# Graph attention on one core: the order of VectorE's clamp and joined Mish product

### What does this kernel compute?

```python
sent = einsum('ed,dhk->ehk', nodes[senders], Wi) + bi
recv = einsum('ed,dhk->ehk', nodes[receivers], Wj) + bj
x = mish(sent + recv)                      # x * tanh(softplus(x))
logits = einsum('ehk,k->eh', x, a_w) + a_b
maxs = segment_max(logits, receivers)
unnorm = exp(logits - maxs[receivers])
weights = unnorm / segment_sum(unnorm, receivers)[receivers]
out = segment_sum(sent * weights[:, :, None], receivers)
result = layernorm(nodes + out)
```

### What does the change do?

In each VectorE slot the clamp of the slot's own group (waiting for its e^z) is issued ahead of the joined Mish product of the group behind it and of the two small steps of the normalisation that stood between them. The other engines' programs stay as they are.

```diff
@@ def slot(i, g) of VectorE
                     par, cols = g % 2, width(g) * P
                     before, third, fourth, coming = i.shift(-1), i.shift(-3), i.shift(-4), i.shift(3)
 
+                    if i.exists:
+                        dve.wait_ge(exp_done, i.count(GROUPS, g + 1))
+                        dve.tensor_scalar(e_buf[:, par, :, 0:cols], e_buf[:, par, :, 0:cols], E_MAX, None,
+                                          ALU.min).then_inc(cut_done, 1)
+
                     j, h = behind(i, g, 1)
                     if j.exists:
                         mish(j, h, 1 - par)
...
                         refine_a(fourth.count(1))
                     if g == 0 and fourth.exists:
                         refine_b(fourth.count(1))
-
-                    if i.exists:
-                        dve.wait_ge(exp_done, i.count(GROUPS, g + 1))
-                        dve.tensor_scalar(e_buf[:, par, :, 0:cols], e_buf[:, par, :, 0:cols], E_MAX, None,
-                                          ALU.min).then_inc(cut_done, 1)
 
                     if g == 1 and third.exists:
```

### What did one profiled run look like?

One profiled execution on the slowest core, in us unless ns is written; L12 is line 12 of the kernel. 1 busy time (PEld: TensorE's weight loads), 2 busy tenths in 40 slices (PEclk: granted clock), 3 DMA queues, 4 the chain that ended last, 5 costly groups with the idle time before them and its releaser, 6 DMA issues.

```text
span 2433.3 us, 59390 instructions
## 1 busy us (share of the span) xinstructions
PE 2318.4 (95%) x17807; PEld 1753.9 (72%) x17807; DVE 2107.7 (87%) x5175; ACT 2029.1 (83%) x2980; POOL 1717.2 (71%) x1829
## 2 busy tenths in 40 slices
PE   3997799999999999999999999999999999999997
PEld 2775577777777777777777777777777777777775
DVE  4776589988899989998999888889998999899987
ACT  1333899999999999999999999999999999999994
POOL 3555777777777777777777777777777777777770
PEclk8998899999999999999999999999999999999999
DMA  6787444444444444444444444444444444444440
GB/s 188 271 290 247 131 128 130 130 129 128 128 127 125 123 126 125 125 122 126 124 125 123 126 124 124 124 125 125 124 124 125 126 124 124 125 126 124 135 119 20
DMA packets 167463, 329.27 MB, mean 135 GB/s; under 512 B 46332, under 2 KB 92002, under 8 KB 167379
## 3 DMA queue, kind: packets, MB, share of 16 engines
q0 software_dynamic: 90208, 252.28, 34.8%
q1 hardware_dynamic: 77202, 76.35, 10.7%
HBM read 273.42 MB, written 56.64 MB: 136 GB/s over the span
## 4 chain that ended last, share of the span: by engine, by line
ACT 42%; DVE 29%; issue 19%; PE 6%; DMA 2%; DVEq 1%; POOL 1%; POOLq 0%; SPq 0%; ACTq 0%
ACT e_buf L780 14%; ACT e_buf L789 14%; ACT e_buf L739 14%; DVE e_buf L1139 11%; DVE h_buf L1112 4%; DVE s_buf L1120 4%; PE z_ps L849 3%; DVE sel L1171 2%; DVE fwd L1177 2%; DVE top L1212 2%; DMA received_rows<-rhl 1%; PE pm L951 1%; DVE nt L1081 1%; DVE dl L1208 1%; DMA xt<-in_x_dram 1%
## 5 line engine op out<-in xcount | busy, mean ns | idle before, releaser
L658 POOL DMA_INDIRECT s_buf<-sent_rows,src_i x1605 | 1597.5, 995 | 548.9 <-issue 500.1
L951 PE MATMUL pm<-s_buf,sel 128*128 128x264 f32 x3210 | 795.1, 390 | 2.1 <-DVE y L1182 2.1
L1112 DVE SCALAR_TENSOR_TENSOR h_buf<-e_buf,z_ps 128x1024 f32<-128x1024 f32 (+1 forms) x428 | 494.1, 1155 | 224.1 <-ACT e_buf L739 217.3
L951 PEld LDWEIGHTS pm<-s_buf,sel 128*128 128x128 f32 x3210 | 583.8, 192 | 80.3 <-issue 3.1
L892 PE MATMUL z_ps<-selT,r_buf 128*128 128x512 f32 (+1 forms) x1712 | 586.4, 424 | 0.0
L780 ACT ACTIVATE e_buf<-e_buf 128x1024 f32<-128x1024 f32 (+1 forms) x428 | 430.7, 1006 | 180.2 <-DVE e_buf L1139 180.2
L889 PE MATMUL z_ps<-ident,s_buf 128*128 128x128 f32 x3210 | 500.7, 276 | 37.5 <-DVE h_buf L1112 17.4
L889 PEld LDWEIGHTS z_ps<-ident,s_buf 128*128 128x128 f32 x3210 | 386.4, 141 | 194.8 <-ACT selT L750 75.3
L1120 DVE TENSOR_TENSOR s_buf<-s_buf,pm 128x1024 f32<-128x1024 f32 (+1 forms) x428 | 486.8, 1137 | 0.2 <-ACT s_buf L769 0.2
L739 ACT ACTIVATE e_buf<-e_buf 128x1024 f32<-128x1024 f32 (+1 forms) x428 | 429.8, 1004 | 13.6
L789 ACT ACTIVATE e_buf<-e_buf 128x1024 f32<-128x1024 f32 (+1 forms) x428 | 430.6, 1006 | 10.3
(11 more groups left out here) (108 smaller groups left out, 1510.0 us busy)
## 6 DMA issues: line engine op xcount, KB each, us to landing
r_buf<-received_rows SPq DMA_DIRECT2D x107, 256.0 KB, 2.8
s_buf<-sent_rows,src_i POOLq DMA_INDIRECT x1605
received_rows<-rhl POOLq DMA_DIRECT2D x98, 256.0 KB, 3.3
x_buf<-in_x_dram SPq DMA_DIRECT2D x106, 128.0 KB, 2.1
out_dram<-y_buf SPq DMA_DIRECT2D x106, 128.0 KB
sent_rows<-sr POOLq DMA_DIRECT2D x98, 128.0 KB, 3.1
xt<-in_x_dram SPq DMA_DIRECT2D x97, 128.0 KB, 3.5
sel<-dst_padded POOLq DMA_DIRECT2D x3, 781.5 KB, 6.0
```

Source lines behind the costliest of these rows:

```text
L658: pool.indirect_dma_start(out=s_buf[:, k, t, 0:D], out_offset=None, in_=s_dram, in_offset=bass.IndirectOffsetOnAxis(ap=src_i[:, k, t:t + 1 ...
L951: last = pe.matmul(acc_ps, sel[:, j.buf, t, :], s_buf[:, j.buf, t, :], start=t == 0, stop=h == GROUPS - 1 and t + GROUPS >= TILES)
L1112: dve.scalar_tensor_tensor(h_buf[:, par, :, 0:w], e_buf[:, par, :, 0:w], 0.5, z_ps[:, par, :, 0:w], ALU.subtract, ALU.mult).then_inc(h_don ...
```

### How fast was the old version?

| what | value |
|---|---|
| time, median of 3 runs | 2434.49 us (2433.11 to 2437.27) |
| profiled execution, its own time | 2435.07 us |
| its span, first to last instruction | 2433.3 us |
| busy: TensorE matmul, VectorE, ScalarE, GpSimd | 2318.4 us (95%), 2107.7 (87%), 2029.1 (83%), 1717.2 (71%) |
| granted TensorE clock, mean | 0.987 |
| chain that ended last | ScalarE 42%, VectorE 29%, issue 19%, TensorE 6% |
| ScalarE idle ahead of the square (L780), released by the clamp (L1139) | 180.2 us over 428 groups |
| VectorE idle ahead of the joined product (L1112), released by ScalarE's L739 | 217.3 us over 428 groups |
| mean of the clamp (L1139), of the joined product (L1112), all widths | 663 ns, 1155 ns |

### What happened to the run time?

Change in run time: +0.91%.

The changed kernel took 2457.03 us (2455.26 to 2459.33), the kernel before 2434.49 us: 1.0091 times as long, 95% interval 1.0075 to 1.0107, 22.5 us slower. The span of the profiled execution is 2456.5 us, the granted clock 0.987 as before.

The account below looks back on a forecast made before the run. It took three engines to keep nearly the same pace in the edge loop, TensorE 95% busy. Terms +0.4 - 0.25 + 0.2, written as +0.33 us, times 107 windows gave +35 us: likeliest 2468 us, range 2425 to 2503.

Parts of the forecast that it names:

- The loops: Edge loop: VectorE's product and clamp release ScalarE's square, 0.42 us idle before each; TensorE's next z needs the product's PSUM half.
- The gain ahead of the three-tile z: Four-tile group ahead of a three-tile z: the step to the next exp was to get 0.25 us shorter.
- "Nothing gained" in a four-tile slot: Four-tile group: exp, product, z and next exp were to take about 5.2 us, what the trace had before.
- The loss at the three-tile slot: Three-tile group: product ends 2.6 us after the exp began, next exp after 4.8 instead of 4.43 us, 0.4 us lost.
- The turned differences: Group whose turned differences come from TensorE, 1.95 us behind z: ScalarE waits for them, slot grows 0.1 to 0.3 us.
- The sum: Per window +0.4 - 0.25 + 0.2, written as about +0.33 us; times 107 windows, +35 us.
- third term: The +0.2 us per window for ScalarE waiting on TensorE's turned differences, from a range of 0.1 to 0.3 us.
- The way to the other side: If z's hand-over stays off the path, ScalarE gains most of 0.25 us in 428 groups: near 2380 us; faster 0.19.

### Why was the prediction right, and where it was not?

The main cause of the loss: with the clamp first, VectorE's joined Mish product ends 2.87 us after its slot's exp began, where it ended after 1.42 us. That product is what frees the PSUM half for TensorE's next z but one. TensorE, at 93 to 95% busy, now has to wait for it in two slots of four: its matmuls stand idle 0.50 us ahead of the z of g = 2, its weight loads 0.51 us ahead of that of g = 3. The z's of g = 0 and 1 then come late behind TensorE's own work, and ScalarE's exps with them. Shown by taking z out of the product, so that TensorE needs only the exp: with the gathers of the three-tile groups left out in both, so that GpSimd doesn't set the pace, the changed order took 2408.8 us without z in the product and 2452.5 us with it. The order of before, with the same two cuts, took 2434.4 us. So with z off the product the early clamp is a gain of 1.05%, and with the hand-over of z on it the change is a loss, of 0.9% in the full kernel.

A second effect stands beside it: VectorE waits for the exp ahead of the early clamp, and all that stands behind it in its list is late by that. It doesn't make the loss, as the changed order without z in the product has it too and is faster, but it takes away part of the gains, as the last of the points below shows.

Point by point:

- **Direction and size.** Forecast were 2468 us and a loss; measured were 2457.0 us and +22.5 us (1.0091 times, 95% interval 1.0075 to 1.0107), within the range of 2425 to 2503 us.
- **The loops.** The prediction read that ScalarE is released by product and clamp, and that TensorE's z hangs on the product. Both hold: ScalarE's idle time ahead of the square went from 180.2 to 6.7 us, and TensorE's ahead of z from 37.5 to 88.6 us.
- **The gain ahead of the three-tile z**, forecast at 0.25 us: it was 0.29 us (5.20 to 4.91).
- **"Nothing gained" in a four-tile slot.** Mis-sized. The step from g = 1 to 2 went from 5.20 to 5.09 us, 0.11 us shorter. The ring of exp, clamp, product and z had been put at about 5.2 us; it runs in 5.09. ScalarE's own work in that slot takes as long: with z off the product the step is 5.09 us as well.
- **The loss at the three-tile slot**, forecast at 0.4 us: it was 0.45 us (4.43 to 4.88), but the reason given was only half of it. The prediction had the z of g = 0 wait for this slot's own product. That product ends 2.55 us after the exp, near the 2.6 forecast, and z begins 0.12 us behind it; but z begins 0.05 us behind TensorE's other work as well, and that work is late by the waits ahead of the z's of g = 2 and 3, which the prediction didn't have. With this slot alone put back to the old order, its product was out of the way 0.64 us ahead of z, and the kernel took 2455.4 us, nothing better; with the clamp ahead in the slots of g = 1 and 2 alone it took 2469.4 us. That the size fitted is in part luck. The forecast's mechanism is there when nothing else has delayed TensorE: with the clamp ahead in the three-tile slot alone TensorE waited 1.05 us for its product, and the kernel took 2497.4 us, the slowest of the four ways to split the change by slots. Of that loss the step behind this slot has 0.23 us per window and the next one 0.33 us, where VectorE's late list holds the clamp.
- **The turned differences**, forecast at 0.1 to 0.3 us: the step from g = 0 to 1 grew by 0.13 us, to 5.41 us. The size is in the forecast's range, the reason isn't shown. TensorE's matmuls take 5.41 us from the start of one z to that of the next, without a gap; ScalarE's own list for the slot ends at the same moment as the second z (1822.01 and 1821.98, its exp begins at 1822.02), and in it ScalarE starts on the turned differences 0.04 us after they are there. Which of the two engines sets the step no run separates; with z off the product it was 5.42 us as well.
- **The sum** was written as +0.33 us per window (its terms, +0.4 - 0.25 + 0.2, make 0.35) and was too high by nearly half: +0.18 us. The four-tile gain (0.11) and the third term's being nearer its lower end account for most of that.
- **The way to the other side**, 2380 us if z stayed off the path, was too hopeful. With z off the path and GpSimd relieved the changed order came to 2408.8 us. What it left out is VectorE's late list. In that kernel TensorE waits 0.56 us per window for VectorE's scans: they end 4.97 us after the exp of g = 2, and 4.13 us after it in the order of before with the same cuts. With the clamp ahead in the slot of g = 0 alone the kernel took 2426.5 us: the early clamp gives 0.30 us there and 0.20 us of it is lost in the next step, because VectorE, which waited 0.89 us for the exp, comes 0.2 us later to the next product and clamp.

### What carries over to other kernels?

When an in-order engine has two jobs that release two other engines, putting one first delays the other by the first job and by the wait for its input: here 1.45 us for the product to win 0.3 us for the clamp. Count, for the job that moves back, the slack of what it releases; where that engine is nearly always busy, expect the delay to show up later than at the slot where it was made. Count too what stands behind both jobs in the list, for a wait at its head makes all of it late. Closing the period as one sum of rows, from an instruction to the same one a window later, shows which waits are in it and which aren't. A change that is applied in every slot of a period should be tried slot by slot: of four slots one gained 8 us (the clamp first for g = 0 alone, 2426.5 us), and the whole lost 22.5.

### What did the runs show of the hardware?

Some of GpSimd's gathers stretch when VectorE works in SBUF at the same time. A gather takes 0.95 us mostly (median); in the changed kernel 187 of 1605 took over 1.2 us, and each of them overlaps a clamp. One of them (start, length):

```profile
1807.11 1.56 POOL L658 DMA_INDIRECT s_buf<-sent_rows,src_i  x1 [0.30 <-issue]
...
1807.86 0.69 DVE L1130 TENSOR_SCALAR e_buf<-e_buf 128x1024 f32<-128x1024 f32 x1 [0.37 <-ACT e_buf L744]
```

With z out of the product, so that the product too has both its inputs in SBUF, the mean gather went from 1026 to 1082 ns and the mean clamp from 674 to 715 ns in the changed order. There 353 gathers took over 1.2 us, and 205 of them overlap a product but no clamp; with z in the product there was none of that kind. One of them:

```profile
1799.74 1.22 DVE L1114 SCALAR_TENSOR_TENSOR h_buf<-e_buf 128x1024 f32<-128x1024 f32 x1
...
1800.25 1.53 POOL L658 DMA_INDIRECT s_buf<-sent_rows,src_i  x1 [0.30 <-issue]
```

Why 56 ns matter: with all gathers this kernel took 2508 us, with those of the three-tile group left out 2409 us. The Trainium skill, "GPSIMD Engine Reference", section Key points, says that GpSimd shares its SBUF interfaces with VectorE and contends with VectorE instructions in a 2-port mode or with two SBUF inputs; for two SBUF inputs these rows agree, 0.6 us for one gather. Whether the clamp ran in a 2-port mode no run here shows. The Trainium skill, "SBUF — State Buffer", section Who interferes with whom, says that of GpSimd and a VectorE instruction in such a mode the one that issues first gets the shared pair for its whole instruction, and the other is blocked. The rows above do not settle that: the gather of 1.56 us began 0.75 us ahead of the clamp and was the one that stretched, while the clamp took its usual 0.69 us.
